# A decoder layer on one core: routed experts with weights split during attention, rows gathered by token number, and results added into the output by DMA

### What does this kernel compute?

```python
x = x + attention(layernorm(x))                     # 16 heads, causal
x = x + token_experts(layernorm(x), token_ids)      # expert = token id // 6250
# the third block, on h = layernorm(x), is the one that the change touches
probs = softmax(h @ gate_w.T)                       # 8 experts
w, selected = top_k(probs, 2);  w = w / w.sum(-1)
combine = sum(one_hot(selected, 8) * w)             # tokens x 8
out = silu(h @ shared_gate.T) * (h @ shared_up.T) @ shared_down.T
y_e = (silu(h @ expert_gate[e].T) * (h @ expert_up[e].T)) @ expert_down[e].T
x = x + out + sum_e combine[:, e] * y_e
```

### Which lines change?

1. All 8 experts' weights join what is split beside attention: 45 pieces of 1152 columns, through one buffer, where there were 33 pieces of 512 columns through two. SyncE stores piece j - 1 and loads piece j near the start of a unit, ScalarE and GpSimd split it at the unit's end. The expert stage loads both parts from DRAM, 4.5 MB for an expert, as soon as the buffer of the expert two before is free.
2. Rows are no longer scattered. They are stored to `x3_rows` in token order, and 32 small indirect DMAs write pairs of (token number, routing weight) into the sorted table `meta`, from which each tile's rows are gathered.
3. The routing weight is applied to the activation of the inner layer; each tile's result is added into `out` by an indirect DMA with an add, which waits for the add before it. The shared result is stored to `out` first. Empty places of a tile point to rows behind the output.
4. The first routed tile's transposes and first products stand inside the last step of the shared stage.
5. The gathers of the rows behind the token experts wait for the one two before.

```diff
+UP, DOWN = KC * 2 * INNER, IC * D
+EXP_AT = CT_COLS + SH_UP_COLS + SH_DOWN_COLS
+PRE_JOBS, PRE_JOB = 45, 1152
+PRE_COLS = PRE_JOBS * PRE_JOB
+assert PRE_COLS >= EXP_AT + EXPERTS * (UP + DOWN)
...
+        x3_rows = nc.dram_tensor("x3_rows", (T + P, D), F32, kind="Internal").ap()
+        meta = nc.dram_tensor("meta", (ETILES * P, 2), F32, kind="Internal").ap()
...
+                j = u - PRE_SLOT
+                if 0 <= j - 1 < PRE_JOBS:
+                    sp.wait_ge(S["pre_lo"], j)
+                    sp.dma_start(pre_parts[:, :, (j - 1) * PRE_JOB:j * PRE_JOB], plain(pre_split[:, :, :])).then_inc(S["pre_stored"], 16)
+                if 0 <= j < PRE_JOBS:
+                    sp.dma_start(pre_raw[:, :], pre[:, j * PRE_JOB:(j + 1) * PRE_JOB]).then_inc(S["pre_loaded"], 16)
...
+            def store_x3(t):
+                sp.wait_ge(S["x3_ready"], t + 1)
+                sp.dma_start(x3_rows[t * P:(t + 1) * P], x3(t)).then_inc(S["x3_stored"], 16)
+
+            def load_expert(e):
+                at = EXP_AT + e * (UP + DOWN)
+                if e == 2:
+                    sp.wait_ge(S["route_e_done"], 1)
+                if e >= 2:
+                    tiles_before = sp.value_load(expert_end[0:1, e - 2:e - 1], min_val=1, max_val=ETILES)
+                for part, used, lo, n in (("up", "e_xT_ready", 0, UP), ("down", "e_aT_ready", UP, DOWN)):
+                    if e:
+                        sp.wait_ge(S[f"{part}_loaded"], 16 * e)
+                    if e >= 2:
+                        sp.wait_ge(S[used], tiles_before + 1)
+                    sp.dma_start(plain(expert_w[:, e % 2, 2 * lo:2 * lo + 2 * n].rearrange("p (l n) -> p l n", l=2)),
+                                 pre_parts[:, :, at + lo:at + lo + n]).then_inc(S[f"{part}_loaded"], 16)
+
+            for t in range(PT):
+                store_x3(t)
+            sp.wait_ge(S["pre_stored"], 16 * PRE_JOBS)
+            sp.wait_ge(S["s_xT_ready"], 1)
+            load_expert(0)
+            for t in range(PT, TILES):
+                store_x3(t)
             for t in range(TILES):
-                sp.wait_ge(S["combined"], TILES + t + 1)
+                if t == TILES - 2:
+                    sp.wait_ge(S["s_up"], TILES)
+                    load_expert(1)
+                if t == META_STEP:
+                    for j in range(2):
+                        sp.wait_ge(S[f"meta_sent{j}"], 16 * TILES)
+                    sp.dma_start(meta_all[:, :, :], meta.rearrange("(t p) c -> p t c", p=P)).then_inc(S["meta_loaded"], 16)
+                sp.wait_ge(S["s_y_out"], t + 1)
                 sp.dma_start(ov[:, t, :], resid[:, t, :]).then_inc(S["stored"], 16)
-            sp.wait_ge(S["stored"], 16 * TILES)
+            for e in range(2, EXPERTS):
+                load_expert(e)
 
...
+                    if i >= 2:
+                        pool.wait_ge(gath[i - 2], 16 * (part + 1))
                     nc.gpsimd.indirect_dma_start(x3(t), None, xs_out[0:tiles * P, :], bass.IndirectOffsetOnAxis(slot_x[:, t:t + 1], 0)).then_inc(gath[i], 16)
...
+            pool.wait_ge(S["zeros_ready"], 5)
+            pool.wait_ge(S["meta_filled"], 16)
             pool.wait_ge(S["route_e_done"], 1)
             for t in range(TILES):
                 for c in range(TOPK):
-                    nc.gpsimd.indirect_dma_start(es, bass.IndirectOffsetOnAxis(slot_e[c][:, t:t + 1], 0), x3(t), None).then_inc(S["scat_e"], 16)
-
-            pool.wait_ge(S["scat_e"], 16 * TOPK * TILES)
-            pool.wait_ge(S["s_row"], PT)
-            load_weights(0, 0)
-            split_weights(0, 0, False)
-
-            pool.wait_ge(S["s_y"], TILES)
-            load_weights(1, 1)
-            next_weights(0, 0)
-            split_weights(0, 1, False)
-            next_weights(1, 1)
-            with pool.Fori(1, EXPERTS // 2 - 1) as i:
-                for p in range(2):
-                    split_weights(i, p)
-                    next_weights(2 * i + p, p)
-            for p in range(2):
-                split_weights(EXPERTS // 2 - 1, p)
-
-
-
-            stored = [pool.value_load(low_stored[0:1, j:j + 1], min_val=16, max_val=16 * len(range(j, ETILES, 2))) for j in range(2)]
-            for j in range(2):
-                pool.wait_ge(S["zero_filled_e"], 32 * -(-ETILES // ZTILES))
-                pool.wait_ge(S[f"e_y_stored{j}"], stored[j])
-            for t in range(TILES):
-                nc.gpsimd.indirect_dma_start(low_rows[:, t, :], None, es_out, bass.IndirectOffsetOnAxis(slot_e[0][:, t:t + 1], 0)).then_inc(S["low_found"], 16)
-
-            for j in range(2):
-                pool.wait_ge(S[f"e_y_stored{j}"], 16 * ((ETILES + 1 - j) // 2))
-            for t in range(TILES):
-                if t >= PT:
-                    pool.wait_ge(S["combined"], TILES + t - PT + 1)
-                nc.gpsimd.indirect_dma_start(high_rows[:, t % PT, :], None, es_out, bass.IndirectOffsetOnAxis(slot_e[1][:, t:t + 1], 0)).then_inc(gath[t % PT], 16)
+                    if t:
+                        pool.wait_ge(S[f"meta_sent{c}"], 16 * t)
+                    nc.gpsimd.indirect_dma_start(meta, bass.IndirectOffsetOnAxis(slot_e[c][:, t:t + 1], 0), meta_src[:, t, c, :], None).then_inc(S[f"meta_sent{c}"], 16)
+
+            def gather(g):
+
+                if g < 2:
+                    pool.wait_ge(S["s_xT_ready"], TILES - 1 + g)
+                else:
+                    pool.wait_ge(S["e_xT_ready"], g - 1)
+                nc.gpsimd.indirect_dma_start(rows[:, g % 2, :], None, x3_rows, bass.IndirectOffsetOnAxis(ids_e[:, g:g + 1], 0)).then_inc(S[f"e_row{g % 2}"], 16)
+
+            def add_rows(g):
+
+                pool.wait_ge(S["e_y_out"], g + 1)
+                if g:
+                    pool.wait_ge(S["e_added"], 16 * g)
+                nc.gpsimd.indirect_dma_start(out, bass.IndirectOffsetOnAxis(ids_e[:, g:g + 1], 0), rows[:, 2 + g % 2, :], None, compute_op=ALU.add).then_inc(S["e_added"], 16)
+
+            pool.wait_ge(S["spare_filled"], 32)
+            pool.wait_ge(S["x3_stored"], 16 * TILES)
+            pool.wait_ge(S["ids_ready"], 1)
+            for g in range(3):
+                gather(g)
+            pool.wait_ge(S["stored"], 16 * TILES)
+            for g in range(ETILES):
+                if g + 3 < ETILES:
+                    gather(g + 3)
+                add_rows(g)
+            pool.wait_ge(S["e_added"], 16 * ETILES)
 
...
-                act.wait_ge(S[f"pre_loaded{j % 2}"], 16 * (j // 2) + 16)
-                if j >= 2:
-                    act.wait_ge(S[f"pre_stored{j % 2}"], 16 * (j // 2))
-                nc.scalar.activation(pre_split[:, j % 2, 0, :], pre_raw[:, j % 2, :], ACT.Copy).then_inc(S["pre_hi"], 1)
+                act.wait_ge(S["pre_loaded"], 16 * j + 16)
+                if j:
+                    act.wait_ge(S["pre_stored"], 16 * j)
...
+                    if ph == "e":
+                        act.wait_ge(S["e_added"], 32 * i + 16 * j - 16)
+                    else:
+                        act.wait_ge(S[f"{ph}_y_stored{j}"], 16 * i)
...
+                        nc.vector.scalar_tensor_tensor(out=part, in0=bank[1][:, 0:W], scalar=meta_all[:, g, 1:2], in1=part, op0=ALU.mult, op1=ALU.mult).then_inc(S["e_act"], 1)
...
-            def combine(t, c, found):
-                row = resid[:, t, :]
-                nc.vector.scalar_tensor_tensor(out=row, in0=found, scalar=weight_e[c][:, t:t + 1], in1=row, op0=ALU.mult, op1=ALU.add).then_inc(S["combined"], 1)
-
-            dve.wait_ge(S["low_found"], 16 * TILES)
-            for t in range(TILES):
-                combine(t, 0, low_rows[:, t, :])
-            for t in range(TILES):
-                dve.wait_ge(S["combined"], t + 1)
-                dve.wait_ge(gath[t % PT], 16 * PARTS + 16 * (t // PT) + 16)
-                combine(t, 1, high_rows[:, t % PT, :])
+            dve.wait_ge(S["meta_loaded"], 16)
+            nc.vector.tensor_copy(ids_e[:, :], meta_all[:, :, 0]).then_inc(S["ids_ready"], 1)
+            step("s", TILES - 1, last=True, following="e")
+            for g in range(ETILES):
+                step("e", g, first=g == 0, last=g == ETILES - 1)
 
...
+            up("s", TILES - 1, shared, False)
+            transpose_rows("e", 0, 0)
+            down("s", TILES - 2, *shared_down, True)
+            transpose_act("s", TILES - 1)
+            pe.wait_ge(S["route_e_done"], 1)
+            e_up(0, place(0), first=True)
+            down("s", TILES - 1, *shared_down, True)
+            e_step(0, 0, first=True)
             pe.wait_ge(S["s_y_out"], TILES)
-            pe.wait_ge(S["route_e_done"], 1)
-            transpose_rows("e", 0, 0)
-            e_up(0, place(0), first=True)
-            feed_forward(e_step, ETILES)
+            e_step(0, 1, second=False)
+            by_twos(pe, e_step, 2, ETILES - 1)
+            e_step((ETILES - 1) // 2, (ETILES - 1) % 2, last=True)
             e_down(ETILES - 1, place(ETILES - 1), True)
 
...
```

(93 more changed lines are left out.)

94 lines of the change are left out of this document (21 added, 73 removed).

### What did one profiled run look like?

The page is one execution under the profiler, slowest core; times in us unless marked ns, Lnnn a source line. Parts: engine busy times, 40 slices in busy tenths (PEclk is TensorE's granted clock), DMA queues, the critical chain, the costliest instruction groups (busy, mean ns, idle before and its releaser), DMA issues.

```text
span 1793.7 us, 26051 instructions
## 1 busy us (share of the span) xinstructions
PE 1677.2 (94%) x8672; PEld 1443.3 (80%) x8673; DVE 924.7 (52%) x1554; ACT 565.4 (32%) x1036; POOL 723.1 (40%) x597
## 2 busy tenths in 40 slices
PE   7999999999999999999999899989959989999790
PEld 5888888888888888888888777878848879999680
DVE  4776666776566776567666642615503222222125
ACT  4444443333333333333333333322101113232220
POOL 4666553554344544344333322010074016577404
PEclk9999999999999999999999999989878999999985
DMA  8777577667645654555445356220041024443415
GB/s 293 265 293 268 190 277 241 246 246 264 211 170 184 227 205 141 189 199 175 177 146 193 128 210 206 73 65 1 1 188 50 0 111 139 171 154 102 144 66 199
DMA packets 97175, 305.29 MB, mean 170 GB/s; under 512 B 9793, under 2 KB 9793, under 8 KB 92481
## 3 DMA queue, kind: packets, MB, share of 16 engines
q1 hardware_dynamic: 85376, 252.24, 40.0%
q0 software_dynamic: 11712, 51.91, 8.2%
HBM read 194.27 MB, written 109.84 MB: 170 GB/s over the span
## 4 chain that ended last, share of the span: by engine, by line
PE 82%; issue 7%; POOL 4%; DMA 2%; DVE 2%; another core or an unknown queue 1%; ACT 1%; SPq 0%; DVEq 0%; ACTq 0%; POOLq 0%
PE bank L315 25%; PE bank L317 25%; PE bank L316 25%; PE bank L1541 2%; PE bank L1514 2%; PE bank L1416 1%; PE bank L1598 1%; DMA x_early<-es_out,slot_e 1%; POOL probs L538 1%; POOL key_sums L548 1%; POOL key_sums L546 1%; DMA rows<-es 1%; POOL x_early L682 1%; POOL key_sums L544 1%
## 5 line engine op out<-in xcount | busy, mean ns | idle before, releaser
L538 POOL TENSOR_TENSOR probs<-probs,causal 128x256 f32<-128x256 f32 x126 | 90.7, 741 | 286.3 <-ACT probs L752 286.1
L315 PE MATMUL bank<-store,wqk 128*128 128x512 f32 x512 | 202.2, 395 | 0.0
L317 PE MATMUL bank<-store,wqk 128*128 128x512 f32 x512 | 202.1, 395 | 0.0
L316 PE MATMUL bank<-store,wqk 128*128 128x512 f32 x512 | 202.0, 395 | 0.0
L1160 DVE TENSOR_TENSOR act_sb<-act_sb,bank 128x352 f32<-128x352 f32 (+1 forms) x93 | 50.6, 559 | 284.4 <-ACT act_sb L844 279.3
L1016 DVE SCALAR_TENSOR_TENSOR resid<-bank,factor,resid 128x512 f32<-128x512 f32 x256 | 189.0, 740 | 10.4 <-PE bank L317 10.3
L844 ACT ACTIVATE act_sb<-bank 128x352 f32<-128x352 f32 (+1 forms) x93 | 44.5, 496 | 344.1 <-PE bank L317 281.5
L1010 DVE TENSOR_TENSOR q_lo<-bank,q_hi 128x512 fp32r<-128x512 f32 x64 | 44.3, 692 | 184.2 <-ACT q_hi L792 184.2
L750 ACT ACTIVATE probs<-bank 128x512 f32<-128x512 f32 x189 | 85.8, 527 | 140.5 <-PE bank L317 140.5
L1024 DVE TENSOR_TENSOR p_lo<-probs,p_hi 128x1280 fp32r<-128x1280 f32 x63 | 120.6, 1915 | 2.2
L1175 DVE TENSOR_TENSOR aT_lo<-bank,aT_hi 64x128 fp32r<-64x128 f32 (+3 forms) x148 | 56.6, 422 | 118.0 <-ACT aT_hi L835 117.2
(11 more groups left out here) (265 smaller groups left out, 4487.1 us busy)
## 6 DMA issues: line engine op xcount, KB each, us to landing
wqk<-wqk_parts SPq DMA_DIRECT2D x96, 512.0 KB, 3.3
store<-wv_parts SPq DMA_DIRECT2D x12, 2048.0 KB
wo<-wo_parts SPq DMA_DIRECT2D x48, 512.0 KB
pre_parts<-pre_split SPq DMA_DIRECT2D x33, 512.0 KB, 5.2
wqk_parts<-wqk SPq DMA_DIRECT2D x16, 1024.0 KB, 5.3
rows<-es SPq DMA_DIRECT2D x39, 256.0 KB
es_out<-rows SPq DMA_DIRECT2D x39, 256.0 KB, 2.0
es<-zeros SPq DMA_DIRECT2D x9, 1024.0 KB
```

The lines of the kernel that those rows point to most:

```text
L315: nc.tensor.matmul(out_ap, a_hi, b_hi, start=first, stop=False)
L316: nc.tensor.matmul(out_ap, a_hi, b_lo, start=False, stop=False)
L317: return nc.tensor.matmul(out_ap, a_lo, b_hi, start=False, stop=last)
L538: nc.gpsimd.tensor_tensor(diagonal, diagonal, causal[:, :, :], ALU.mult).then_inc(S["masked"], 1)
```

### How long did it take before?

| | |
|---|---|
| time, median of 3 runs | 1793.72 us (1791.84 to 1796.04) |
| profiled execution: its time, its span | 1795.27 us, 1793.7 us |
| busy, share of the span | PE 94%, PEld 80%, DVE 52%, ACT 32%, POOL 40% |
| mean granted clock of TensorE | 0.963 of full speed |
| bytes moved by DMA | 305.29 MB, 170 GB/s |
| chain of waits, by engine | PE 82%, issue 7%, POOL 4%, DMA 2%, DVE 2% |
| the 32 scatters of rows into `es` | issued from 1302.0 to 1341.8 us, 0.97 us of GpSimd each |
| low part of a piece of 512 columns, GpSimd (L501) | 33 times, 1294 ns |

### What did the forecast say?

The prediction took TensorE to bound the kernel nearly everywhere, with losses beside DMA traffic of the routed experts. Gains of 81 us and costs of 16 us gave 1793.7 - 81 + 16 = 1729 us, range 1698 to 1768.

### What happened to the run time?

The kernel now needs 3.2% less time.

The kernel with the change took 1738.26 us (median of 4 runs, 1730.12 to 1740.27) beside 1794.88 us before: a ratio of 0.9675, 95% interval 0.9639 to 0.9711, or 57 us less. The profiled execution took 1738.61 us, its span 1736.9 us.

A forecast was written before the change was run, and what follows sets the result against it.

The forecast's parts named there:

- Both stalls go: Shared stage beside 32 row scatters, last routed tiles beside result gathers: TensorE's losses of 28 and 17 us vanish.
- The first tile begins inside the shared stage: Hand-over to the routed stage: starting the first tile inside the shared stage saves about 6 of 10 us lost.
- One add stands for what followed the last tile: Behind the last tile: 38 us to the end become one add, taken as 8 us; 30 us gained.
- Attention loses 8 us through ScalarE's wait on the one buffer: Attention, 45 pieces in one buffer: stores of 9 us or more make ScalarE's wait leak, costing 8 us.
- The adds lag while weights load: Routed stage: chained adds keep up with the tiles except while 4.5 MB of weights load, costing 8 us.
- The forecast strong rival: Accumulating add takes 9 us, 39 tiles cost 2.3 us more each, attention loses 45 us: about 1848 us; slower 0.05.

### Why the time came out so

The prediction was 1729 us, between 1698 and 1768; 1738.26 us was measured, 57 us less than before. Range and direction held. In the profiles 56.8 us were gained where 65 were forecast: three terms came out 5.5, 5.2 and 6.3 us worse than predicted, one of them for a wrong reason, and 6.8 us that the prediction did not have made up for one of these. To that extent the closeness of the number is luck.

**The main cause.** The kernel before issued 32 indirect scatters of rows, and later 16 indirect gathers, one every 1.3 us and without a wait between them, and TensorE nearly stopped beside them: 35 instructions in 34 us in the shared stage, 74 in 29 us near the end of the routed one. The change replaces the scattered rows by pairs of numbers and drops the gather; its own 32 small scatters also wait, so that at most two are under way. That the waits and not the bytes matter was shown by the kernel before with at most two of these transfers under way at a time: the same rows moved, TensorE ran 50 of 50 us beside the scatters, the shared stage fell from 271.0 to 244.1 us (244.9 with the change) and the routed one from 287.7 to 267.5 us, and the kernel took 1746.28 us, ratio 0.9719 (0.9694 to 0.9744). This edit of a few waits earns 51 us of the change's 57; its four runs (1743.85 to 1750.28 us) all lie above the four of the change (1730.12 to 1740.27 us). The rest of the change trades 24.5 us gained behind the last product, about 7 us of overlap between the stages and 6.8 us behind attention for 13.2 us lost in attention and about 14 us lost to weight loads. How unpaced transfers stop TensorE was not shown. They did not pile up: each scatter's bytes had moved 2.4 to 3.2 us after its issue.

**Both stalls go (28 and 17 us predicted).** Right in size: the shared stage became 26.1 us shorter, pacing alone took 20.2 us off the routed one, and the last tiles issue 302 instructions in 50 us again. The reason given, that pairs of numbers replace rows, was not needed: the rows themselves, paced, cost TensorE nothing.

**The first tile begins inside the shared stage (6 us predicted).** Not measured alone. The paced kernel, without this overlap, needed 267.5 us from the last shared to the last routed product; the changed kernel, with the weight loads of experts 2 to 7 all but left out, 260.8 us. The difference of 6.7 us agrees, though the two differ in more than the overlap.

**One add stands for what followed the last tile (30 us predicted, 24.5 measured).** Mis-sized: 8 us were taken for the add, and 13.1 us pass from its issue at 1723.8 us to the end. The add itself landed in 4.8 us. The rest is GpSimd's closing `DRAIN` instruction, which in the changed kernel runs 7.91 us behind GpSimd's wait for the add (1728.74 to 1736.65 us), while no bytes move. With that wait on SyncE, in one run, the drain began behind the last issue instead, ended 7.91 us behind it, and 5.3 us in place of 8.7 us passed between the last bytes and the end. The kernel before also ended with GpSimd's drain, at 1793.43 us, 14.9 us behind its last gather; there the stores were done only 1.9 us before the end, so that less of it showed.

**Attention loses 8 us through ScalarE's wait on the one buffer (13.2 us measured).** Wrong in its reason. The prediction took 9 us or more for a store, and it landed in 5.6 us. ScalarE waited for a piece's load only once, for 0.6 us, and with the experts' pieces moved by DMA but not worked on TensorE had no idle time around 620 and 870 us at 278 to 301 GB/s, so the traffic and the buffer cost nothing there. The cost is GpSimd's 2.67 us for the low part of a piece (1.30 us before) in the few units that also hold a layer norm and two scatters. There GpSimd's work stands in a row, piece, scatters, mask, and VectorE's small multiply stands still during the piece. VectorE around 350 us in the changed kernel:

```profile
346.95 2.47 DVE L1037 TENSOR_TENSOR denom<-denom,gate_den 128x4 f32<-128x4 f32 x1
349.45 0.18 DVE L1038 RECIPROCAL factor<-denom 128x4 f32<-128x4 f32 x1
349.55 0.97 DVE L905 TENSOR_SCALAR xrows<-resid,meanvar,rstd 128x512 f32<-128x512 f32 x2
...
355.10 1.68 DVE L1016 CAST p_hi<-probs 128x1280 fp32r<-128x1280 f32 x1 [2.12 <-POOL probs L556]
```

GpSimd in the same stretch:

```profile
346.72 2.67 POOL L515 TENSOR_TENSOR pre_split<-pre_raw,pre_split 128x1152 fp32r<-128x1152 f32 x1 [5.69 <-ACT pre_split L701]
351.04 1.20 POOL L571 DMA_INDIRECT xs<-xrows,slot_part  x1 [1.65 <-DVE xrows L905]
352.55 0.98 POOL L571 DMA_INDIRECT xs<-xrows,slot_part  x1 [0.31 <-issue]
353.56 1.44 POOL L556 TENSOR_TENSOR probs<-probs,causal 128x256 f32<-128x256 f32 x2
```

The piece ends at 349.39 us, the multiply at 349.42 us, the normalized rows follow, the scatters wait 1.65 us for them, the mask waits for the scatters, and VectorE's rounding of the probabilities waits 2.12 us for the mask. From the start of the piece to the start of the mask it is 6.84 us here; before the change it was 5.45 us (345.65 to 351.10). With GpSimd's part all but left out in the 15 of 45 units that hold the scatters, attention ended 11.8 us sooner in one run (1030.5 against 1042.3 us), of 13.2 us lost; with both engines' work left out of the last 30 pieces, wherever they stand, 9.1 us sooner. With the part cut into six short instructions the multiply took 0.38 us and the scatters no longer waited for the rows, yet the six took longer, piece to mask was still 6.47 us (345.82 to 352.29), and attention ended at 1039.6 us: shortening the one wait does not help while GpSimd's total grows.

**The adds lag while weights load (8 us predicted, 14.3 measured).** Right in its cause, too small, and incomplete in its path. With only 32 columns of each later weight loaded, the routed stage fell from 275.1 to 260.8 us. The prediction had taken the 2.9 us of a plain scatter in a stretch that moved 211 GB/s, and called the queues quiet there; with few weights loaded an add lands in 4.9 us, beside a load in up to 10.7 us. But TensorE did not wait for adds, and ScalarE only 10.7 us in all; TensorE waited 7.5 us for gathered rows, which landed after up to 9.4 us (4.4 us in the median), and behind such waits its granted clock fell, to 0.66 in the mean of 1630 to 1640 us, so that it also worked slower. GpSimd issues gathers and adds alternately, so an add that lands late delays the next gather too.

**Not foreseen:** from the end of attention to the first shared product the changed kernel took 159.8 us, and 159.7 to 164.0 us in its variants, against 166.6 and 168.8 us without the change. No run tells what this gain comes from. The change also makes the gathers in this stretch wait for the one two before; that was not tried alone.

The forecast strong rival, that the accumulating add would be slower than a tile, did not happen: with few weights loaded, all adds landed in 4.4 to 5.0 us, and GpSimd waited for one only once, 4.0 us, in 39 tiles of 6.7 us. Only adds beside a weight load took longer than a tile.

### What carries over to other kernels?

Where TensorE slows down beside a row of indirect transfers, and either waits for nothing the profile shows or waits at the end of a chain for "an unknown queue" in a program of one core, a few waits are worth trying first: limit the transfers under way to two, and only then think of moving fewer bytes; here that alone gave 51 us of 57. When work is moved into a stage that looks half idle, look at the fullest units of that stage and at the engine order in them, not at the mean: 15 of 45 units made nearly all of the loss. Large loads that stream beside small gathers doubled the gathers' latency here; it seems wise to prefetch deeper there, and not to put a gather behind another transfer in one engine's order, but neither was tried. At a program's end, look in the trace for what runs behind GpSimd's last work: here a drain of 7.9 us.

### What did the runs show of the hardware that was not expected?

- Scatters of rows issued every 1.28 us (about 205 GB/s), two or three under way, left 0.7 to 2.8 us from one start on TensorE to the next where it was slowest (1328 to 1347 us); issued every 1.55 us on average, at most two under way (163 GB/s over the stretch), they slowed nothing. By what path they reach TensorE is open. One of the slow matmuls before, which waits for nothing ("issue"):

```profile
1334.72 0.58 PE L316 MATMUL bank<-sh_down_lo,aT_hi 128*128 128x512 f32 x1 [2.21 <-issue]
```

- The second stall, beside the gathers, looks different. TensorE ran until 1693.4 us and then waited 14.2 us for VectorE, which waited for ScalarE, and ScalarE for something that the profile cannot name, until 0.5 us after the last gathered bytes had moved (1706.0 us):

```profile
1687.74 18.77 another core or an unknown queue
1706.53 0.47 ACT act_sb L844
```

- A VectorE multiply of 128x4, 0.22 us in the median, took until GpSimd's instruction had ended, 2.40 us. The Trainium skill, page "SBUF — State Buffer", section "SBUF: two separate sides", states that a VectorE operation with two SBUF inputs and a GpSimd operation that reads SBUF share one pair of ports under an exclusive lock for the whole instruction. The trace agrees: 349.42 against 349.39 us.
- An indirect add of 128 rows of 2 KB into DRAM landed in 4.9 us in the median and cost GpSimd 1.58 us to issue, where a plain gather cost 0.98 us. Loads of 4.5 MB beside it (326 to 372 GB/s in all from 1624 to 1630 us) stretched its landing to 10.7 us.
